# Ternary FFN weights by one clamp and a shifted fp8 write, and another order of the attention slots

### What does this kernel compute?

```python
def attn(x, Wq, Wk, Wv, Wo, W_gamma, b_gamma, W_lambda, b_lambda):   # x: (16, 2048, 1024), H = 16, DK = 64
    q, k, v = proj(Wq), proj(Wk), proj(Wv)
    k = k / jnp.maximum(jnp.linalg.norm(k, axis=-1, keepdims=True), 1e-12)
    k_bar = k.mean(axis=-1)
    gamma = sigmoid(W_gamma * k_bar + b_gamma)
    lam = sigmoid(W_lambda * k_bar + b_lambda)
    rho = (1.0 - lam) * gamma
    def step(S, inp):
        q_t, k_t, v_t, rho_t = inp
        S = r * S + (1.0 - r) * jnp.einsum('bhv,bhk->bhvk', v_t, k_t)      # r = rho_t[..., None, None]
        return S, jnp.einsum('bhv,bhvk->bhk', q_t, S)
    ...
    return jnp.einsum('btd,ed->bte', out, Wo)

def act_quant_fake(x):
    scale = 127.0 / jnp.clip(jnp.max(jnp.abs(x), axis=-1, keepdims=True), EPS, None)
    return jnp.clip(jnp.round(x * scale), -128.0, 127.0) / scale
def weight_quant_fake(w):
    scale = 1.0 / jnp.clip(jnp.mean(jnp.abs(w)), EPS, None)
    return jnp.clip(jnp.round(w * scale), -1.0, 1.0) / scale
def ffn(x):                                                           # 1024 -> 4096 -> 1024
    h = gelu(bitlinear(layernorm(x, ln1_w, ln1_b), w1, b1))
    return bitlinear(layernorm(h, ln2_w, ln2_b), w2, b2)

x = x + layernorm(attn(layernorm(x), ...))
x = x + layernorm(ffn(layernorm(x)))
```

### Which lines change?

- Weights: ScalarE computes relu(w x scale + 1) and VectorE min(., 2) + 11 (or - 13) in one pass that writes fp8, so that the write itself rounds, to 11, 12 or 13. The stored weight is the ternary one plus 12 (in every second tile of the second matrix minus 12). For the first matrix ScalarE sums each row of the quantized activations and puts -12 times the sum into the seed of the PSUM bank; in the second the offset is the same for all outputs of a token, and the layer norm behind takes it out.
- FFN start: all PSUM banks are seeded by ScalarE, the first two after a matmul that opens them.
- Attention slots: three Q/V steps instead of two stand ahead of the second scores on TensorE, one instead of two behind the outputs. ScalarE frees the two Q/V banks ahead of the exponentials of the decay, with the input norm and one or two weight tiles in front of them. The sum over K stands ahead of the quantization on VectorE and alone releases the output projection. GpSimd masks the decay of chunk c+1 instead of c+2.

```diff
-    clipped_by_scalar = lambda n: n % 4 == 2
+    SHIFT = 12.0
+
+
+    def shift_of(n):
+
+        return SHIFT if n < 32 or n % 2 == 0 else -SHIFT
...
-        round_mid[c] = list(range(max(0, n - 1), n + 2))
-        round_end[c] = [n + 2] if c < Q1 else [n + 2, n + 3]
-        clip_mid[c] = list(range(max(0, n - 2), n))
-        clip_end[c] = [n, n + 1] if c < Q1 else list(range(n, n + 4))
+        scale_start[c] = [n, n + 1] if c > Q0 else []
+        scale_end[c] = [n + 2, n + 3] if c > Q0 else [0, 1, 2, 3]
+        clip_mid[c] = scale_start[c]
+        clip_end[c] = scale_end[c]
...
         for c in range(NTT + 1):
...
+            if c + 1 < NTT:
+                mask(c + 1)
...
-            if c + 2 < NTT:
-                mask(c + 2)
...
+        def open_pair(n):
+
+            if n == 0:
+                e.wait_ge(b1_in, 16)
+            else:
+                e.wait_ge(yfm_out, NTT)
+            for half in range(2):
+                i = e.matmul(F1[n][:, half * 512:(half + 1) * 512], identb[:], b1x[:, 0:512],
+                             start=True, stop=True)
+            i.then_inc(opened, 1)
...
             scores(c, 0)
             if p + 1 < NP:
-                qv_proj(p + 1, 4 * i)
-                qn += 1
+                for k in range(2):
+                    qv_proj(p + 1, 4 * i + k)
+                    qn += 1
             if i == 0 and p + 1 < NP:
                 gates(p + 1)
             if p + 1 < NP:
-                qv_proj(p + 1, 4 * i + 1)
+                qv_proj(p + 1, 4 * i + 2)
                 qn += 1
             scores(c, 1)
...
+                open_pair(0)
             y_out_(c)
             if p + 1 < NP:
-                for k in range(2, 4):
-                    qv_proj(p + 1, 4 * i + k)
-                    qn += 1
+                qv_proj(p + 1, 4 * i + 3)
+                qn += 1
             o_proj(c)
+            if c == NTT - 1:
+                open_pair(1)
...
         def ffn1(c, j):
             n = 4 * c + j
-            seeded = n >= 2
-            if seeded:
-                e.wait_ge(seed_done, n - 1)
+            e.wait_ge(seed_done, n + 1)
             if c == 0:
                 e.wait_ge(w1_in[j], 16)
-                e.wait_ge(b1_in, 16)
-                e.wait_ge(yfm_out, NTT)
             for half in range(2):
                 out = F1[n % 2][:, half * 512:(half + 1) * 512]
-                if not seeded:
-
-                    lo = j * 1024 + half * 512
-                    e.matmul(out, dsc[:], b1x[:, lo:lo + 512], start=True, stop=False)
                 for kc in range(8):
                     lo = kc * HID + j * 1024 + half * 512
                     i = e.matmul(out, qxfm[c % 2][:, kc * 128:(kc + 1) * 128],
                                  w1r[:, lo:lo + 512], start=False, stop=(kc == 7),
-                                 skip_group_check=seeded)
+                                 skip_group_check=True)
...
+        def k_sum(c):
             lo = ((c // 2) % 2) * 32 + (c % 2) * 16
             e.wait_ge(k_out, c + 1)
-            step(e.tensor_reduce(ssq[:, lo:lo + 16], ksq[:].rearrange("p (h j) -> p h j", j=DK),
-                                 AX.X, ALU.add))
             L.done(e.tensor_reduce(ksm[:, lo:lo + 16], k_bank(c)[:].rearrange("p (h j) -> p h j", j=DK),
+                                   AX.X, ALU.add), ksm_done)
+
+        def k_square_sum(c):
+            lo = ((c // 2) % 2) * 32 + (c % 2) * 16
+            L.done(e.tensor_reduce(ssq[:, lo:lo + 16], ksq[:].rearrange("p (h j) -> p h j", j=DK),
                                    AX.X, ALU.add), kred_done)
+
+        def k_reduce(c):
+            k_sum(c)
+            k_square_sum(c)
...
-            if clipped_by_scalar(n):
-
-                if n >= 4:
-                    e.wait_ge(wqo_st[n % 4], 16 * (n // 4))
-                L.done(e.tensor_scalar(wqo[n % 4][:], wst[k % 6][:], 2.0, -1.0, ALU.min, ALU.add,
-                                       saturate=False), fw_q)
-                return
-            step(e.tensor_scalar(wst[k % 6][:], wst[k % 6][:], -BIGM, 1.0, ALU.add, ALU.min))
             if n >= 4:
                 e.wait_ge(wqo_st[n % 4], 16 * (n // 4))
-            L.settle()
-            L.done(e.tensor_scalar(wqo[n % 4][:], wst[k % 6][:], -1.0, None, ALU.max, saturate=False), fw_q)
+            L.done(e.tensor_scalar(wqo[n % 4][:], wst[k % 6][:], 2.0, shift_of(n) - 1.0, ALU.min,
+                                   ALU.add, saturate=False), fw_q)
...
-            if gating:
-                gate_om(p + 1)
             if c >= 1:
                 ln_out_a(c - 1)
             if c < NTT:
                 decay_scores(c, 0)
+            if gating:
+                gate_om(p + 1)
             if c >= 1:
                 ln_out_b(c - 1)
             if c < NTT:
...
             if c < NTT:
                 scale_q(c)
                 shrink_state(c)
+            if c + 6 < NTT:
+                unload_xT(c + 6)
+            if c + 4 < NTT:
+                k_sum(c + 4)
+            if c < NTT:
+                add_state(c)
             for n in clip_mid.get(c, []):
                 quant_tile(n)
-            if c + 6 < NTT:
-                unload_xT(c + 6)
-            if c < NTT:
-                add_state(c)
             if c + 4 < NTT:
-                k_reduce(c + 4)
+                k_square_sum(c + 4)
...
-        def round_tile(n):
+        def scale_tile(n):
             k = 64 + n
             e.wait_ge(fw_in[k % 6], 16 * (k // 6 + 1))
             w = wst[k % 6][:]
-            if clipped_by_scalar(n):
-                step(e.activation(w, w, AF.Identity, bias=bigm[:], scale=swcol[:, n // 32:n // 32 + 1]))
-                L.settle()
-                L.done(e.activation(w, w, AF.Relu, bias=smo[:, 2:3]), wr_ready)
-                return
-            L.done(e.activation(w, w, AF.Identity, bias=bigm[:],
+            L.done(e.activation(w, w, AF.Relu, bias=ones[:, 0:1],
                                 scale=swcol[:, n // 32:n // 32 + 1]), wr_ready)
...
-        ln_in_c(6)
         for c in range(NTT + 1):
             p, i = c // 2, c % 2
             last = p + 1 >= NP
             sums = [n for n in sum_at.get(c, []) if not summed_by_vector(n)]
-            if c < NTT and i == 0:
-                decay(c + 1, 0)
-                if not last:
-                    gate_end(p + 1)
+            early = [] if c == 13 else sums[:1]
+            if c + 6 < NTT:
+                ln_in_c(c + 6)
+            for n in early:
+                sum_tile(n)
+            for n in scale_start.get(c, []):
+                scale_tile(n)
             if c < NTT and not last:
                 unload_qv(p + 1, 4 * i)
-            if i == 1 and c + 1 < NTT:
-                decay(c + 1, 0)
-            if c < NTT and not last:
                 unload_qv(p + 1, 4 * i + 1)
+            if c < NTT and i == 0 and not last:
+                gate_end(p + 1)
             if c == 0:
                 for n in range(28, 32):
                     cast_centred(n)
             if c + 1 < NTT:
+                decay(c + 1, 0)
+            if c < NTT and not last:
+                unload_qv(p + 1, 4 * i + 2)
+            if c + 1 < NTT:
                 decay(c + 1, 1)
-            if c == Q0:
-                e.wait_ge(th_ready, 1)
-            for n in round_mid.get(c, []):
-                round_tile(n)
             if c + 4 < NTT:
                 unload_k(c + 4)
             if c == NTT - 1:
                 unload_t(qxfm[0][:], qx_fill[0])
             if c < NTT:
                 unload_y(c)
+                if c == 13:
+                    for n in sums:
+                        sum_tile(n)
                 if not last:
-                    unload_qv(p + 1, 4 * i + 2)
+                    unload_qv(p + 1, 4 * i + 3)
                 if c + 1 < NTT:
                     cast_state(c)
-                if not last:
-                    unload_qv(p + 1, 4 * i + 3)
             if i == 1 and c + 4 < NTT:
                 gate_norm(p + 2)
+            late = [] if c == 13 else sums[1:]
+            if c == Q0:
+                e.wait_ge(th_ready, 1)
+            for n in late[:1]:
+                sum_tile(n)
+            for n in scale_end.get(c, [])[:1]:
+                scale_tile(n)
             if i == 1 and c + 4 < NTT:
                 gate_log(p + 2)
-            if c + 7 < NTT:
-                ln_in_c(c + 7)
-            for n in sums[:1]:
+                gate_rho(p + 2)
+            for n in late[1:]:
                 sum_tile(n)
-            if i == 1 and c + 4 < NTT:
-                gate_rho(p + 2)
-            for n in sums[1:]:
-                sum_tile(n)
-            for n in round_end.get(c, []):
-                round_tile(n)
+            for n in scale_end.get(c, [])[1:]:
+                scale_tile(n)
...
         def seed(n):
             c, j = n // 4, n % 4
+            if n < 2:
+                e.wait_ge(opened, n + 1)
+            else:
```

(68 more changed lines are left out.)

### What does the profiler show before the change?

One profiled execution on the slowest core, in us unless ns is written; L12 is line 12 of the kernel. 1 busy time (PEld: TensorE's weight loads), 2 busy tenths in 40 slices (PEclk: granted clock), 3 DMA queues, 4 the chain that ended last, 5 costly groups with the idle time before them and its releaser, 6 DMA issues.

```text
span 1772.7 us, 33190 instructions; the slowest of 8 cores (1762.1 to 1772.7 us)
## 1 busy us (share of the span) xinstructions
PE 1572.1 (89%) x10745; PEld 878.8 (50%) x10806; DVE 1386.2 (78%) x2204; ACT 1171.2 (66%) x1954; POOL 156.0 (9%) x201
## 2 busy tenths in 40 slices
PE   2788879788788878858999999999999999999996
PEld 1555556555555545524454445454544444444443
DVE  3677788678888888776888787878787878787865
ACT  3678788677778778727666656575757575757571
POOL 0111111111111111100000000000000000000000
PEclk9899999889998899879999999999999999999998
DMA  8878889785888777896010101010101010101000
GB/s 276 265 212 261 269 290 284 240 301 181 262 261 252 247 227 234 264 209 191 33 40 28 45 25 48 25 49 24 48 25 48 25 48 25 48 25 48 25 25 24
DMA packets 76345, 241.89 MB, mean 136 GB/s; under 512 B 8720, under 2 KB 26256, under 8 KB 71696
## 3 DMA queue, kind: packets, MB, share of 16 engines
q1 hardware_dynamic: 75456, 236.09, 42.2%
q0 software_dynamic: 720, 3.67, 1.4%
HBM read 200.93 MB, written 42.47 MB: 137 GB/s over the span
## 4 chain that ended last, share of the span: by engine, by line
PE 59%; DVE 15%; DMA 10%; issue 7%; ACT 6%; POOL 1%; SPq 1%; DVEq 1%; ACTq 0%; POOLq 0%
PE F L812 24%; PE F1a L797 13%; PE F1b L797 12%; DMA s_E<-lts 4%; PE KO L607 4%; DMA s_w1r<-qw1s 2%; PE TPa L720 2%; PE TPb L720 2%; DVE s_wst L1008 1%; DVE s_xres L874 1%; DVE s_ksm L901 1%; DVE s_Ab L952 1%; DMA pts<-s_ltp 1%; ACT s_E L1337 1%; ACT s_wst L1288 1%
## 5 line engine op out<-in xcount | busy, mean ns | idle before, releaser
L812 PE MATMUL F<-s_w2r,s_qhfm 128*128 128x512 fp8e4 x2048 | 465.4, 381 | 1.0 <-ACT s_qhfm L1362 1.0
L812 PEld LDWEIGHTS F<-s_w2r,s_qhfm 128*128 128x128 bf16 x2048 | 195.7, 98 | 215.2 <-issue 5.0
L797 PE MATMUL F1a<-s_w1r,s_qxfm 128*128 128x512 fp8e4 x1024 | 233.1, 381 | 5.9 <-ACT s_qxfm L1362 5.5
L797 PE MATMUL F1b<-s_w1r,s_qxfm 128*128 128x512 fp8e4 x1024 | 231.6, 379 | 0.0
L1474 ACT ACTIVATE s_gel<-F1a,s_c1col 128x1024 f16<-128x1024 f32 x64 | 71.0, 1109 | 182.4 <-PE F1a L797 182.4
L607 PE MATMUL KO<-s_wk,s_xnT 128*128 128x512 bf16 x452 | 135.1, 465 | 42.3 <-DVE s_xres L874 37.5
L797 PEld LDWEIGHTS F1a<-s_w1r,s_qxfm 128*128 128x128 bf16 x1024 | 100.4, 98 | 127.9 <-issue 8.4
L1337 ACT ACTIVATE s_E<-s_E,s_ebias 128x128 f32<-128x128 f32 x512 | 156.1, 389 | 10.7 <-POOL s_E L530 10.7
L797 PEld LDWEIGHTS F1b<-s_w1r,s_qxfm 128*128 128x128 bf16 x1024 | 98.9, 98 | 113.5 <-issue 0.2
L1016 DVE TENSOR_REDUCE s_sm<-s_gel 128x1 f32<-128x4096 f16 x32 | 141.4, 4420 | 3.5
L1481 ACT ACTIVATE s_junk<-s_gel 128x1024 f16<-128x1024 f16 x128 | 134.2, 1048 | 6.1 <-ACT s_gel L1474 0.4
(11 more groups left out here) (177 smaller groups left out, 2715.3 us busy)
## 6 DMA issues: line engine op xcount, KB each, us to landing
s_E<-lts SPq DMA_DIRECT2D x32, 1024.0 KB, 9.0
s_wst<-w1T SPq DMA_DIRECT2D x64, 512.0 KB, 9.4
s_wst<-w2T SPq DMA_DIRECT2D x64, 512.0 KB, 9.1
s_xin<-x SPq DMA_DIRECT2D x32, 512.0 KB, 9.2
s_Pb<-pts SPq DMA_DIRECT2D x64, 256.0 KB, 9.9
s_xres<-x SPq DMA_DIRECT2D x32, 512.0 KB, 10.2
x2s<-s_xres SPq DMA_DIRECT2D x32, 512.0 KB, 8.5
s_xq<-x2s SPq DMA_DIRECT2D x32, 512.0 KB, 4.3
```

The source lines that it names most:

```text
L797: i = e.matmul(out, qxfm[c % 2][:, kc * 128:(kc + 1) * 128], w1r[:, lo:lo + 512], start=False, stop=(kc == 7), skip_group_check=seeded)
L812: i = e.matmul(F2[:, eh * 512:(eh + 1) * 512], qhfm[:, kc * 128:(kc + 1) * 128], w2r[:, kc * D + eh * 512:kc * D + (eh + 1) * 512], start= ...
```

### How fast was the old version?

| | |
|---|---|
| time, median of 3 (lowest to highest) | 1772.88 us (1770.19 to 1773.42) |
| profiled execution, its own time | 1774.38 us |
| its span on the slowest core | 1772.7 us (cores: 1762.1 to 1772.7) |
| TensorE busy | 1572.1 us, 89% |
| VectorE busy | 1386.2 us, 78% |
| ScalarE busy | 1171.2 us, 66% |
| GpSimd busy | 156.0 us, 9% |
| DMA | 241.89 MB, mean 136 GB/s |

### What was predicted before the run?

It took VectorE's load to bound quantization slots, with a DMA floor near 21.8 us, and TensorE the FFN. 1772.9 - 32 (quantization slots) - 4 (earlier slots) + 1 (FFN start) = 1738 us, range 1714 to 1762.

### Faster or slower?

Run time went up by 0.94%.

| | before | after |
|---|---|---|
| time, median (lowest to highest) | 1772.88 us (1765.68 to 1786.64) | 1789.74 us (1787.47 to 1794.36) |
| ratio | | 1.0094, 95% interval 1.0077 to 1.0110 |
| span of the profiled execution, by core | 1762.1 to 1772.7 us | 1774.0 to 1788.1 us |
| VectorE busy | 1386.2 us | 1345.7 us |
| ScalarE busy | 1171.2 us | 1213.5 us |

The account below looks back on a forecast made before the run.

Parts of the forecast that it names:

- VectorE's load as the limit of a quantization slot: Quantization slots: VectorE, most loaded at 21.0 of 23.9 us, loses 2.1 us per slot; 2.0 us taken from each of 16.
- The DMA floor of 21.8 us per slot: Quantization slots: at the earlier stage's 275 GB/s instead of 251, a 23.9 us slot can't go much below 21.8 us.
- Three Q/V steps ahead of the second scores: Attention slots, TensorE: three steps of 2.1 us cover the 2.71 us wait and keep the clock up, relieving up to 2.3 us.
- strongest way to the slower side: ScalarE's other work and later mask delay third Q/V step and second scores: 0.3 us more per slot, about 1782 us; slower 0.09.
- The late mask: Part of the slower case: a later mask ahead of ScalarE's exponentials helps delay the third Q/V step; no size of its own.
- The earlier slots: Slots before weight quantization, VectorE at 112.19 of 150 us, DMA share already 0.84: 0.3 us from each of 14, 4 us.
- The FFN: FFN: ScalarE's row sum of about 1.1 us per chunk stays off the path; the start may lose 1 us.

### Why was the prediction wrong?

The prediction was 1738 us, 35 us faster; the kernel took 1789.74 us against 1772.88, 0.94% slower.

**The main cause.** In VectorE's list of a slot the change moves the sum over K, and the copy of the input transposes in front of it, ahead of two weight quantizations; the addition of the state now stands behind the sum too. The sum needs ScalarE's copy of K. Before, those instructions filled the time until the copy was done; in the changed kernel VectorE waits there, 17.3 us in 12 slots of one core (before, 3.7 us in 4), and the filler follows behind. It then lies on the chain that leads from slot to slot: K projection, ScalarE's copy of K, VectorE's list, and from there to the next K projection by way of ScalarE's input norm and the third Q/V step or of the output norm. With the sums put back behind the filler (and the copy of the transposes behind the quantizations) the kernel took 1762.93 us instead of 1789.74; with the gate's difference, the other piece of VectorE's order, also put back, 1754.17 us; and the new VectorE order alone, on a kernel with only the new quantization, took it from 1751.48 to 1795.05 us. In the slots without quantization the filler is the state's addition alone, and the loss is smaller but there: slots 0 to 13 took 277.4 us in the changed kernel, 270.6 before, and 271.2 with the sums put back.

**The new VectorE order was not priced.** The sum of the prediction weighed the saved passes and the relief of TensorE's wait, and took 2.0 us per quantization slot and 0.3 us per earlier slot off; the diff's move of the sum over K got no term, for it neither adds nor removes work. This is the step that failed: in place of nothing the new VectorE order cost 43.6 us on the kernel with the new quantization, and 26.8 of the changed kernel's us came back with the place of the sum. Where each engine works its list in sequence, the order is itself a cost. In a slot with the new VectorE order the two quantizations start only behind the sum and its wait of 2.72 us. The Trainium skill ("PSUM — Partial Sum Buffer", section "Engine vs sequencer instructions") says that the queues of ScalarE, VectorE and GpSimd are strictly first in, first out; the trace agrees with it there.

**VectorE's load as the limit of a quantization slot: mostly right.** The prediction took 2.1 us less work per slot for 2.0 us less time. With the new quantization alone, the time between outputs fell from 366.1 to 341.2 us over 16 slots, 1.6 us each, and the kernel took 1751.48 us, 21 us less than before; the forecast for this part was 32. Its load of 21.0 us per slot was worked out from one long slot of 23.9 us; the mean was 19.67. Its claim that the saving shows in the time holds in that order of the work and fails in the new one, where VectorE's busy time per slot fell from 19.67 to 17.08 us and its idle time rose from 2.98 to 5.89.

**The DMA floor of 21.8 us per slot: the rate about right, the slot too long.** It was worked out from a slot of 23.9 us, a rate of 251 GB/s there and of 275 GB/s elsewhere. Slots 14 to 29 took 22.65 us on average, and the same working from them gives 20.7 us, an estimate. With the new quantization alone they took 20.99 us, a stretch moved 278 GB/s, and VectorE waited 18.4 us in 7 waits for stores of ternary weights from 450 to 750 us (before, 4.3 in 3). So the transfers likely held back part of the saving there; how much of the missing 11 us is theirs was not tried. The changed kernel moved only 241 GB/s in its quantization stretch, so this is not why it was slow.

**Three Q/V steps ahead of the second scores: the mechanism right, the gain absent.** The wait for the second scores went, and the matmuls of the K projections fell from 459 to 402 ns on average. But the third step needs a bank that ScalarE frees behind an input norm and weight tiles, so TensorE waits 2.83 and 4.61 us there in two slots and that step runs at half clock. The prediction named this as its strongest way to the slower side and gave 1782 us, near the measured time by luck, as this wait did not set it: with ScalarE's two Q/V unloads moved ahead of the norm and tiles, the wait fell from 72.0 to 10.0 us over the attention stage and the kernel took 1791.58 us, no faster than the 1789.74; with only two steps ahead of the second scores it took 1785.74 us. The wait was real and on the chain, but it is one of two ways from VectorE's list to the next K projection: with it gone, the chain goes through the output norm, and the K projection behind a wait runs at the lower clock (6.12 us for 16 matmuls against 4.45 in one slot).

**The late mask: not the cause either.** Masking one slot ahead as before made the changed kernel slower, 1815.70 us.

**The earlier slots: wrong.** The prediction took 4 us off slots 0 to 13 and they grew by 6.8 us, from the same VectorE order. With the new quantization alone they took 268.1 us, 2.5 less than before.

**The FFN: right.** Forecast: 1 us lost at its start, the row sums off the path. From the last output copy to the end it takes 988.1 us against 986.9, and TensorE is busy 840.00 of 840 us in its steady part.

**What stays open.** The reason for the 26 us of the earlier mask; how the loss divides between the sum over K and the copy of the input transposes, which moved together (in all 88 quantization slots counted the sum waits again behind that copy, which speaks for the sum); and whether the orders other than VectorE's cost anything: VectorE's order put back whole (1754.17 us, 0.9920 of the kernel before on its chip) and the new quantization alone (1751.48, 0.9868) differ by 3 to 9 us, and their intervals overlap.

### What carries over to other kernels?

Read a reordering engine by engine for what each moved instruction waits for, and for what used to run in that wait: an instruction moved ahead of independent work turns that filler into work behind the wait. A wait that a trace shows on the busiest engine need not be the one that pays: follow the chain that leads from slot to slot, and test a wait by removing it alone. When a change bundles a saving and new orders, time the saving by itself; here it was worth 21 us and the orders took 38 back.

### What did the runs show of the hardware?

- A wait can cost TensorE twice. In the changed kernel 8 matmuls with 256 columns took 1.04 us in a busy stretch, and 1.87 us right behind a wait of 2.83 us; the 16 matmuls of a K projection took 3.63 us in one slot with no wait directly ahead of them, and before the change 15 took 5.69 behind a wait of 0.96 us. These are near the two levels of 2.4 and 1.2 GHz. In the quantization stretch from 450 to 600 us the mean granted clock was 0.92 before, 0.89 in the changed kernel and 0.98 with the new quantization alone, and TensorE's idle time over the attention stage was 118.1, 129.4 and 100.9 us: the kernel that waits less also computes faster. VectorE's new order alone, on the kernel with the new quantization, took the clock of that stretch from 0.98 to 0.90. The Trainium skill ("Trainium Architecture — The Big Picture", section "The five engines, in one table") names 1.2 GHz as the cold and 2.4 GHz as the sustained clock of TensorE; the durations above agree.
- The seed with a bias column beside its scale column took 1.21 us for 128x1024 on ScalarE, against 1.12 us with the scale column alone, both from bf16 into PSUM.
- DMA engines at a mean busy share of 0.84 were not full: with the new quantization alone the stretch from 450 to 600 us ran at 0.93. But it moved 278 GB/s, hardly more than the 275 GB/s of an earlier stretch of the kernel before at 0.84, so the share is not a measure of the rate.
